# Order of GpSimd's last scatters, block 0 in four columns, later zeros, and ten base units in the first half

### What is the reference?

```
ef  = silu(edge_attr @ We1 + be1) @ We2 + be2      # 5000 edges, 128 -> 512 -> 512
msg = ef * x[dst]                                  # rows of x (10000 x 512) gathered by dst
agg = segment_sum(msg, src)                        # added up per node
y   = x + silu(agg @ Wn1 + bn1) @ Wn2 + bn2
out = layernorm(x + y)                             # over each row's 512 values, all 10000 rows
```

### What was edited?

Four things. In the last round GpSimd's scatters stand ahead of its base step (the power), and ScalarE splits the late tiles at earlier places. Block 0 is loaded as four transfers of 128 columns with a semaphore each, and TensorE waits for each column where it turns it. The zeros that fill the first block of `msg_rows` are sent three tiles later, after the fourth message. `PLAIN` goes from 11 to 10: ten base units stand in either half, and those of the second half are 3.6 ticks apart where they were 4.

```diff
-    PLAIN, PROMPT = 11, 8
+    PLAIN, PROMPT = 10, 7
...
+    def late_offset(u):
+        return 18 * (u - PLAIN) // 5
+
     STEP_TICK = [{step: 4 + 3 * u + n for step, n in EARLY.items()} if u < PLAIN else
-                 {step: FIRST_LATE + J * (u - PLAIN) + n for step, n in LATE.items()} for u in range(UNITS)]
+                 {step: FIRST_LATE + late_offset(u) + n for step, n in LATE.items()} for u in range(UNITS)]
     for u in range(PLAIN, UNITS):
-        STEP_TICK[u]["load"] = SECOND + (J * (u - PLAIN) - 6 if u > PLAIN + 2 else 2 * (u - PLAIN))
+        STEP_TICK[u]["load"] = SECOND + (late_offset(u) - 6 if u > PLAIN + 3 else 2 * (u - PLAIN))
...
                 if m == 0:
-                    sp.dma_start(msgs[:, 0, :, :], msg_rows[0:M, :].rearrange("(k p) h -> p k h", p=P)
-                                 ).then_inc(s["first_in"], 16)
+                    for c in range(C):
+                        w = slice(P * c, P * c + P)
+                        sp.dma_start(msgs[:, 0, :, w], msg_rows[0:M, w].rearrange("(k p) h -> p k h", p=P)
+                                     ).then_inc(first_in[c], 16)
...
-            sp.wait_ge(s["zeros_set"], 1)
-            zeros = squares[:, 0:2, :].rearrange("p a h -> p (a h)").bitcast(F32)
-            sp.dma_start(msg_rows[0:M, :].rearrange("(k p) h -> p k h", p=P),
-                         zeros.unsqueeze(1).broadcast_to([P, J, H])).then_inc(s["zeros_out"], 16)
             for m in range(ROUNDS):
                 for j in range(J):
                     if j == 1 and m + 2 < ROUNDS:
                         load_attr(m + 2)
+                    if m == 1 and j == 1:
+                        sp.wait_ge(s["zeros_set"], 1)
+                        sp.wait_ge(s["msg_ready"], J)
+                        zeros = squares[:, 0:2, :].rearrange("p a h -> p (a h)").bitcast(F32)
+                        sp.dma_start(msg_rows[0:M, :].rearrange("(k p) h -> p k h", p=P),
+                                     zeros.unsqueeze(1).broadcast_to([P, J, H])).then_inc(s["zeros_out"], 16)
...
-            sp.wait_ge(s["first_in"], 16)
+            sp.wait_ge(first_in[C - 1], 16)
...
-                    base_step(tick)
+                    if m < ROUNDS - 1:
+                        base_step(tick)
                     for n in range(sent_by(tick - 1), sent_by(tick)):
                         scatter_msg(n // J, n % J)
+                    if m == ROUNDS - 1:
+                        base_step(tick)
...
+                if m == ROUNDS - 1:
+                    split_late(0)
                 base_step(tick_of(m, 2))
...
                 if m == ROUNDS - 1:
-                    split_late(0)
                     copy_mask(0)
...
                     split_late(1)
+                    split_late(2)
...
                 base_step(tick_of(m, 3))
-            split_late(2)
...
             def first_turned(c):
+                pe.wait_ge(first_in[c], 16)
...
-            pe.wait_ge(s["first_in"], 16)
             pe.wait_ge(s["mask_copied"], 2)
```

More of the change, by code:

```diff
@@ L175, in gnn_kernel @@
             "base_added base_mean base_square base_stats base_aggr base_var_ready base_rstd_ready base_shift_ready base_rows "
-            "zeros_set zeros_out late_hot_ready late_below late_index_ready late_high late_low late_out first_in wn1_low_pool "
+            "zeros_set zeros_out late_hot_ready late_below late_index_ready late_high late_low late_out wn1_low_pool "
             "mask_mm mask_copied same_T_mm same_T_ready same_out t_mm scan_done agg_hi_ready agg_lo_ready u_mm u_hi_ready u_silu u_lo_ready "
@@ L186, in gnn_kernel @@
         base_in = [sem(f"base_in{b}") for b in range(RING)]
+        first_in = [sem(f"first_in{c}") for c in range(C)]
         we2_in = [sem(f"we2_in{c}") for c in range(C)]
```

### What did one profiled run look like?

How to read it: one execution, slowest core, us unless ns; L and a number is a source line. 1 busy time by engine, 2 the same in 40 slices (tenths; PEclk the granted TensorE clock), 3 DMA queues, 4 the chain that set the end, 5 groups by cost and what they waited for, 6 DMA issues and landing times.

```text
span 457.8 us, 6540 instructions
## 1 busy us (share of the span) xinstructions
PE 422.9 (92%) x2078; PEld 341.9 (75%) x2078; DVE 361.8 (79%) x857; ACT 306.3 (67%) x561; POOL 284.6 (62%) x262
## 2 busy tenths in 40 slices
PE   7997999999999899389999999999999999999960
PEld 5775888888887677277788888888888888878850
DVE  4994688988999999635969797988979796968470
ACT  6563557988878889416395868777686868685720
POOL 5986357888888875671027575757574747462661
PEclk9998999999999999879999999999999999999995
DMA  6495757899999998597459958484746443211110
GB/s 209 131 330 166 170 186 211 226 315 319 291 312 291 372 302 291 171 306 298 138 172 357 333 171 277 144 280 146 271 150 225 135 162 118 101 62 67 49 75 37
DMA packets 45704, 95.79 MB, mean 209 GB/s; under 512 B 16721, under 2 KB 19025, under 8 KB 42854
## 3 DMA queue, kind: packets, MB, share of 16 engines
q1 hardware_dynamic: 18228, 50.85, 32.6%
q0 software_dynamic: 27024, 44.51, 31.1%
q10 hardware_dynamic: 418, 0.02, 0.1%
HBM read 59.00 MB, written 42.02 MB: 221 GB/s over the span
## 4 chain that ended last, share of the span: by engine, by line
PE 63%; DVE 11%; POOL 8%; DMA 7%; issue 6%; ACT 2%; SPq 0%; POOLq 0%; DVEq 0%; ACTq 0%
PE y_bank L1031 7%; PE y_bank L1036 7%; PE y_bank L1032 7%; PE z_bank L1069 5%; PE z_bank L1064 5%; PE z_bank L1065 5%; PE s_bank L1005 3%; PE z_bank L837 3%; PE z_bank L845 3%; PE z_bank L839 3%; DMA rows<-in_x,dst_int 3%; POOL rows L433 3%; PE s_bank L1064 2%; PE s_bank L1065 2%; PE s_bank L1069 2%
## 5 line engine op out<-in xcount | busy, mean ns | idle before, releaser
L1111 DVE TENSOR_TENSOR act_lo<-silu,act_hi 128x500 fp32r<-128x500 f32 (+2 forms) x80 | 53.5, 681 | 45.1 <-ACT silu L766 36.9
L837 PE MATMUL z_bank<-we_lo,act_hi 128*125 128x512 f32 x160 | 65.6, 410 | 3.6 <-ACT z_bank L617 3.5
L754 ACT ACTIVATE act_hi<-agg_T 128x512 fp32r<-128x512 f32 (+1 forms) x40 | 24.9, 623 | 61.3 <-DVE agg_T L1442 60.7
L433 POOL DMA_INDIRECT rows<-in_x,dst_int x40 | 54.7, 1367 | 16.5 <-issue 11.0
L666 ACT ACTIVATE base<-base,base_shift,base_rstd 128x512 f32<-128x512 f32 (+1 forms) x79 | 60.0, 813 | 5.3 <-DVE base_shift L1232 5.3
L839 PE MATMUL z_bank<-we_hi,act_hi 128*125 128x512 f32 x160 | 63.3, 396 | 0.0
L475 POOL DMA_INDIRECT msg_rows<-rows,pos_int x37 | 48.5, 1310 | 21.3 <-issue 19.6
L502 POOL TENSOR_TENSOR base_rstd<-base_var,minus_half 128x4 f32<-128x4 f32 x20 | 25.7, 1286 | 56.9 <-DVE base_var L1227 56.7
L1031 PE MATMUL y_bank<-act_hi,wn_lo 128*128 128x512 f32 (+1 forms) x152 | 59.3, 390 | 0.4 <-ACT silu L766 0.4
L1032 PE MATMUL y_bank<-act_hi,wn_hi 128*128 128x512 f32 (+1 forms) x152 | 59.0, 388 | 0.0
L492 POOL DMA_INDIRECT rows<-in_x,own_index x40 | 41.7, 1043 | 18.0 <-issue 10.7
(11 more groups left out here) (212 smaller groups left out, 1056.2 us busy)
## 6 DMA issues: line engine op xcount, KB each, us to landing
base<-in_x SPq DMA_DIRECT2D x19, 1024.0 KB, 8.6
out_rows<-base SPq DMA_DIRECT2D x11, 1024.0 KB, 8.4
msgs<-msg_rows SPq DMA_DIRECT2D x9, 1024.0 KB, 8.1
attr<-in_edge_attr SPq DMA_DIRECT2D x10, 250.0 KB, 10.3
base<-in_L_gnn_We SPq DMA_DIRECT2D x4, 256.0 KB, 5.1
base<-in_L_gnn_Wn SPq DMA_DIRECT2D x1, 1024.0 KB, 5.6
msg_rows<-squares SPq DMA_DIRECT2D x1, 1024.0 KB, 10.6
msgs<-in_L_gnn_Wn SPq DMA_DIRECT2D x1, 1024.0 KB, 13.1
```

The lines of the kernel that those rows point to most:

```text
L433: pool.indirect_dma_start(out=rows[0:RP, xd_slot(m), j, :], out_offset=None, in_=x, in_offset=bass.IndirectOffsetOnAxis(ap=dst_int[:, J * ...
L837: pe.matmul(bank, hi[:, k, :], we2_lo[:, k, :], start=(k == 0 and not seeded), stop=False, skip_group_check=seeded)
L1111: nc.vector.tensor_tensor(target, whole, high.bitcast(F32), ALU.subtract).then_inc(s[name], 1)
```

### What were the times without the change?

| | before |
|---|---|
| profiled execution | 459.57 us, span 457.8 us |
| TensorE (PE) busy | 422.9 us, 92% |
| VectorE (DVE) | 361.8 us, 79% |
| ScalarE (ACT) | 306.3 us, 67% |
| GpSimd (POOL) | 284.6 us, 62% |
| DMA | 95.79 MB, mean 209 GB/s |
| chain that ended last | PE 63%, DVE 11%, POOL 8%, DMA 7%, issue 6% |

### What was predicted before the run?

It took PE as full in the second half and one chain as setting the time where the halves meet. Gains of 8 and 1.5 us less 2 us gave 7.5 us off 459.5, so 452 us, range 446 to 457.5.

### What happened to the run time?

New time over old: 1.031, so slower.

The changed kernel takes 474.02 us (median of four runs, 470.21 to 476.37), against 459.55 us before: a ratio of 1.031, 95% interval 1.023 to 1.040. The profiled execution took 470.21 us, 3.8 us under the median; its span is 468.3 us.

The account below looks back on a forecast made before the run.

Parts of the forecast that it names:

- charged 2 us for its steps' new places: Second half: one more, closer-spaced unit fits DVE's and ACT's idle time; its steps fall elsewhere among the updates, costing 2 us.
- the strongest way to the other side: Squares and sums ahead of updates stall PE 1.5 us in some eight rounds, 12 us: 464 us; slower by over 1%: 0.08.
- 8 us at the junction of the halves: Where the halves meet: PE starts 7 us earlier, plus 1 to 2 us if the clock stays up; say 8 us.
- 1.5 us at the start: Start: without 1 MB of zeros ahead, gathered rows land some 2 us earlier; zeros still share the end, so 1.5 us.
- The scatter ahead of the power: Junction, GpSimd: tile 36's scatter can start near 179.3, 3.5 us earlier, so the load goes out near 185.2.
- 3.5 to 4 us for that column: Block 0's load: the first column, a quarter of a 7.36 us load with a fixed part, takes 3.5 to 4 us.
- TensorE's pause: Junction: PE's own last tile ends a little before 187.5 and it starts near 189, so its pause is short.
- the hope that a shorter pause would keep the clock up: Start of the second half: if the clock stays up after PE's short pause, another 1 to 2 us are gained.

### Why was the prediction wrong?

**The main cause.** The change made the kernel slower, 474.02 us against 459.55, because the base units of the second half stand 3.6 ticks apart instead of four, a round being four ticks. At four ticks each step of every unit stands at the same place in its round, between the same instructions of its engine. At 3.6, rounded down to whole ticks, the gaps are three or four ticks, and the steps wander through the round into places where an in-order engine holds back work that TensorE needs. With only the base units put back (eleven early, the others four ticks apart) and everything else of the change kept, the kernel took 453.70 us. With nine late units as before, but 3.6 ticks apart and loaded accordingly, it took 477.40.

**How a wrong place costs.** Two mechanisms, each shown by itself and in the main additive:

- A unit's variance goes from VectorE to GpSimd, which takes its power, and back to VectorE for the shift. At the old place GpSimd had sent its gathers and scatters and stood waiting for the variance. At five of the new ones VectorE waits at the shift, 12.9 us in all: in the longest, 5.92 us, GpSimd sent the end of its base scatters and four gathers before the power, the next block's scan stood behind the shift, and TensorE then stood still for 2.09 us. With GpSimd taken out of this loop, so that the late units' rows are not scaled by the root, the time fell by 8.7 us.
- ScalarE's four squares of one unit, at times with two norms of another, fall between two of the updates that free TensorE's banks, some 4.4 us of work where TensorE then waits up to 2.53 us: 8.3 us in seven waits. The norms come on top where the gap is three ticks, because one unit's squares and the last two norms of the unit before it then have the same tick; the two longest of the seven waits, 2.53 and 1.81 us, stand right behind such a pair. With squares of 8 columns instead of 512, which leaves the other columns out of the variance, the time fell by 9.7 us.

With both taken out the kernel took 458.30 us. The part of the second half behind the first scan had grown by 17.8 us (256.2 to 274.0 in the profiled executions; by the medians of the runs the moved base units cost 20.3 us, 474.02 against 453.70). The two account for 12.3 of the 17.8, and 5.5 us stay without a run of their own. The waits of TensorE that were left, 6.7 us, were for ScalarE's and VectorE's outputs.

On TensorE the 17.8 us can be followed in another way. Its waits from 215 us on grew from 0.9 to 13.8 us. The clock fell behind some of them: after the wait of 2.53 us it was granted 0.50 of full speed in 288 to 290 us, and the matmul at 288.56 us took 0.79 us where that in the same place of an earlier chain, at 282.97, took 0.50. Over 215 to 250, 250 to 300 and 350 to 400 us the granted clock was 0.95, 0.97 and 0.97 where it had been 1.00. Counting the missing share of each stretch as lost, I estimate 4.8 us for that, and 12.9 and 4.8 are 17.7. So part of what a stall costs comes after the stall.

**The step that failed.** I read that VectorE and ScalarE had 7.0 and 14.1 us idle in 50, concluded that one more unit fits, and charged 2 us for its steps' new places. This term was mis-sized: the places cost 17.8 us in the profiled executions, and with nine units at the new spacing they cost no less (477.40 us). Idle time in a window says how much work fits, not whether the work may stand between two given instructions. Nine units four ticks apart, all but the last moved by half a round, cost 8.5 us (462.15 against 453.70). The outcome that I named as the strongest way to the other side, squares and sums ahead of the updates at 1.5 us in each of eight rounds, was right in kind and named one of the two mechanisms (measured: 8.3 us in seven waits). It gave the other, GpSimd's power, no price, though the profile before showed in GpSimd's waits from 215 us on

```profile
POOL base_rstd L502 <- DVE base_var L1227: 52.6, 9, 25.1
```

which says that the power had been placed where GpSimd is free: it waited for the variance, and not VectorE for the power.

**The other terms.** I expected 8 us at the junction of the halves and 1.5 us at the start, 9.5 together; the first scan of the second half came 7.3 us earlier (201.6 to 194.3). Of that, 3.25 us were there when the last awaited tile's product was made, more than the 1.5: the wait for gathered rows fell from 3.1 to 1.4 us with the zeros out of the way, the product behind it came 2.05 us earlier (0.36 of that was there before the zeros went out), and in 25 to 50 us the granted clock was 1.00 of full speed where it had been 0.93. The junction itself gave about 4 us, not 8. The scatter ahead of the power did start early, but it took 2.77 us on GpSimd instead of 1.54, and the load that waits for its landing went out 7.2 us after its start instead of 5.9. And the first of four columns reached TensorE 6.3 us after its load was issued; the whole block had taken 7.4, so a quarter of the bytes saved 1.1 us; I had estimated 3.5 to 4 us for that column. TensorE's pause was not short either: its own last tile ended at 183.8 us instead of 187.5, and 5.70 us of waiting were left. With the base units put back, these parts made the kernel 5.2 us faster than before (ratio 0.989, 0.981 to 0.997).

### What carries over to other kernels?

When background work is woven into a loop of in-order engines, keep its period a whole number of rounds, so that a place that has been found good is good in every round. The whole period is not enough by itself: four ticks apart at another place cost 8.5 us here. If the count doesn't fit, leaving a unit in another stretch, as the kernel before does, may be better than squeezing the spacing. Before such a move, list for each step what stands just before it on its engine and what stands behind it: a loop that leaves an engine and comes back (VectorE to GpSimd and back) can cost all that the other engine has queued ahead of its step, whatever the busy shares say.

### What did the runs show of the hardware that I had not expected?

Columns of 256 KB, in rows of 512 bytes, landed a median 6.4 us after their issue, a whole block of 1 MB in rows of 2 KB 7.3 us: at that point of the kernel, with scatters and gathers on the same DMA engines (their mean busy share was 0.83 in 185 to 190 us), a quarter of the bytes in rows a quarter as long landed hardly sooner. Whether the short rows, the three columns issued behind the first or the other traffic held it up, no run separates. The Trainium skill ("DMA: Bandwidth & Descriptors", Anatomy of one DMA) gives for a transfer issued by GpSimd a fixed 2.0 us plus the bytes at 436 GB/s, by which a column issued that way would take an estimated 2.6 us; these were issued by SyncE and shared the engines, and the measurement is what counts here.

TensorE stood still for 8.51 us before the second half in the kernel before, and the stretch of 190 to 200 us was granted 0.52 of full speed, about the lower of its two levels; the groups of four transposes that began at 196.03, 198.65 and 201.91 us took 1.11, 1.05 and 0.60 us. In the changed kernel the pause was 5.70 us; the clock was 0.50 in 190 to 192 us and 0.90 in 192 to 194, and the groups at 189.54 and 192.14 us took 1.09 and 0.72 us. So the hope that a shorter pause would keep the clock up was not met with 5.70 us: it fell again, but the low stretch after the start was over by the second group instead of the third.
